# One set of statistics for two norms, and a first weight chunk split without GpSimd, in an eight-core decoder block

## The chip, the cores and the metric

The program runs on the 8 cores of one Trainium2 chip. A batch row (512 tokens of 512 features) is worked on by two cores, each of which writes one half of its tokens. The metric is the device time of the slowest core, in microseconds (us), the median over runs. Engines are named as in the profile: PE is TensorE, DVE is VectorE, ACT is ScalarE, POOL is GpSimd, SP is SyncE, which here only issues transfers.

## The reference

What matters of it, with the shapes cut:

```python
# the input norm, without gamma and beta, then a retention block of two layers:
x = x + _L0_attn_ref(_layernorm(x, axis=-1), ...)
# inside _L0_attn_ref, for layer i:
xn  = layer_norm(x, ln_gamma, ln_beta)          # EPS = 1e-5
ret = msr(xn, Wq[i], Wk[i], Wv[i], Wg[i], Wo[i], ...) + x
rn  = layer_norm(ret, ln_gamma, ln_beta)
x   = gelu(rn @ W1[i] + b1[i]) @ W2[i] + b2[i] + ret
# then a quantized expert block and a gated MLP, each behind a norm of its own
```

The first layer's `layer_norm` is so a norm of something that has just been normed. With m and v as mean and variance of the raw row, the first norm gives y = (x - m) * (v + eps)^-0.5. The mean of y is 0 and its variance v / (v + eps), so the second norm, before gamma and beta, is (x - m) * (v + eps)^-0.5 * (v / (v + eps) + eps)^-0.5.

## The kernel before, in words

Each core holds its batch row's residual in `X` (tile name `resid`, 4 tiles of 128 tokens). Rows are normed with tokens on partitions (`x_rows`), turned by TensorE with transposes, scaled by gamma and beta on ScalarE (`x_affine`), and split into a high and a low part (`x_turned`), since every fp32 product is made of three products in the fast fp32r form (`split_product`, lines 195 to 197). Weights come from DRAM in chunks of 128x2048 (`raw_in`) and are split in the same way into `w_in`: `WSPLIT` = 1024 columns by GpSimd alone (high L1517, low L1540), the rest by ScalarE (high, L804) and VectorE (low, L1029). Two chunks fit at a time.

The attention stage goes through 8 items of a chunk and a half of the tokens, in the order (0,0), (1,0), (0,1), (1,1), and so on, so that item 0 needs chunk 0 and item 1 chunk 1, both with the first half of the tokens, and item 2 is the first that needs the second half. In an item TensorE makes k and v rows, q, turns the keys (L361), makes the scores (L390), the state product of k and v (L377, only for a chunk's first half) and the gate (L887 is its SiLU on ScalarE). VectorE scales v (`v_decayed`, L1167) and makes low parts of q and k; GpSimd makes the low parts of v (L1553) and k's rows (L1559). `centre_stacked` (L1171) is a small constant, which the group norm's first matmul needs.

Nothing is scheduled: each engine runs the list written for it, in program order, and waits on counting semaphores (`SIGNALS`). Before item 0 the lists are these. SyncE issues two x tiles, chunk 0, the second half of x, six tables, chunk 1, and the first output weights. VectorE runs `first_norms`, that is statistics and rows of the input norm for tiles 0 and 1 and then again for the layer norm, the low part of chunk 0, `ln_split` and `input_stats` for the second half. GpSimd makes the powers (v + eps)^-0.5 of the norms and the first 1024 columns of chunk 0. Chunk 1 and the second half's rows are work of item 0.

```python
            for kind in ("in", "ln"):
                for t in range(HT):
                    norm_pow(kind, t, (t,))
            split_in(0)
            norm_pow("in", HT)
```

This is GpSimd's list ahead of item 0.

## Time and profile before

| | us |
|---|---|
| median of 3 runs | 534.59 (534.18 to 534.74) |
| the profiled execution's own time | 534.28 |
| span of its slowest core (core 3) | 532.4 |
| spans of all cores | 530.6 to 532.4 |
| TensorE busy on core 3 | 490.5 (92%) |
| VectorE, GpSimd, ScalarE busy | 366.0, 242.3, 205.2 |

A span runs from the first to the last instruction of a core; the run's time is somewhat longer than the span of its slowest core. Busy times overlap, and matmul records are pipelined, so a record of 0.28 us does not mean that a matmul starts only every 0.28 us.

### The profile page before, as it was taken

The numbers are of one execution on the slowest core, as the hardware profiler recorded it, in microseconds if no ns is written. First come the engines' busy times: TensorE is split into PE (matmuls) and PEld (weight loads), VectorE is DVE, ScalarE is ACT, GpSimd is POOL, SyncE is SP. The second block draws the span as 40 slices with busy tenths as digits, with TensorE's granted clock in tenths as the row PEclk, the third lists the DMA queues.
The fourth block names the chain that finished last, engine by engine and source line by source line (L and its number), as shares of the span: only waits on it lengthen the run. The fifth ranks groups of instructions, "written<-read, shape, count | busy, mean of one in ns | idle before, by whom it ended". The sixth has DMA issues, their size and how long they took to land.

```text
span 532.4 us, 8721 instructions; the slowest of 8 cores (530.6 to 532.4 us)
## 1 busy us (share of the span) xinstructions
PE 490.5 (92%) x3480; PEld 439.8 (83%) x3480; DVE 366.0 (69%) x566; ACT 205.2 (39%) x391; POOL 242.3 (45%) x181
## 2 busy tenths in 40 slices
PE   0589999999999999999999999999997788999997
PEld 0588999888899988989998889999975445999996
DVE  4777766669656266667666696496566985699883
ACT  1254544463433133444445634153221641342320
POOL 2632662683363264226726733632514601565751
PEclk9999999999999999999999999999999899899999
DMA  7602200524223020013006382212020010045421
GB/s 221 201 2 97 103 1 9 228 81 156 82 79 100 21 79 1 1 71 125 4 4 235 117 298 100 80 70 89 12 96 14 19 61 2 7 164 187 195 82 41
DMA packets 10344, 47.07 MB, mean 88 GB/s; under 512 B 1728, under 2 KB 2112, under 8 KB 5952
## 3 DMA queue, kind: packets, MB, share of 16 engines
q1 hardware_dynamic: 10016, 46.42, 24.6%
q8 instruction: 28, 0.46, 0.4%
q10 hardware_dynamic: 288, 0.09, 0.1%
q14 instruction: 12, 0.10, 0.1%
HBM read 45.99 MB, written 0.52 MB: 87 GB/s over the span
## 4 chain that ended last, share of the span: by engine, by line
PE 70%; DVE 10%; POOL 8%; issue 7%; ACT 4%; DMA 1%; SPq 0%; POOLq 0%; ACTq 0%; DVEq 0%
PE bank L195 21%; PE bank L197 20%; PE bank L196 20%; PE bank L433 2%; PE bank L390 2%; POOL w_in L1540 1%; POOL ffn_hidden L1517 1%; POOL w_in L1517 1%; DMA resid<-x_rows_dram 1%; DVE x_rows L1068 1%; POOL rstd L1526 1%; DVE stats L1055 1%; DVE w_in L1029 1%; PE bank L417 1%; POOL w_in L1531 1%
## 5 line engine op out<-in xcount | busy, mean ns | idle before, releaser
L195 PE MATMUL bank<-x_turned,w_in 128*128 128x256 f32 x528 | 151.8, 287 | 0.4 <-issue 0.4
L196 PE MATMUL bank<-x_turned,w_in 128*128 128x256 f32 x528 | 150.0, 284 | 0.0
L197 PE MATMUL bank<-x_turned,w_in 128*128 128x256 f32 x528 | 149.9, 284 | 0.0
L195 PEld LDWEIGHTS bank<-x_turned,w_in 128*128 128x128 f32 x528 | 101.8, 193 | 2.5 <-ACT x_turned L1004 0.9
L196 PEld LDWEIGHTS bank<-x_turned,w_in 128*128 128x128 f32 x528 | 101.8, 193 | 0.9
L1517 POOL TENSOR_TENSOR ffn_hidden<-hidden,one 128x512 fp32r<-128x512 f32 x41 | 49.8, 1217 | 115.1 <-ACT hidden L924 77.3
L197 PEld LDWEIGHTS bank<-x_turned,w_in 128*128 128x128 f32 x528 | 101.8, 193 | 0.0
L1029 DVE TENSOR_TENSOR ffn_hidden<-hidden,ffn_hidden 128x512 fp32r<-128x512 f32 x41 | 53.8, 1321 | 47.7 <-POOL ffn_hidden L1517 47.7
L1540 POOL TENSOR_TENSOR w_in<-raw_in,w_in 128x1024 fp32r<-128x1024 f32 x25 | 64.6, 2582 | 2.0
L195 PE MATMUL bank<-w_out,ffn_hidden 128*128 128x512 f32 x164 | 64.7, 394 | 0.0
L196 PE MATMUL bank<-w_out,ffn_hidden 128*128 128x512 f32 x164 | 64.1, 391 | 0.0
L197 PE MATMUL bank<-w_out,ffn_hidden 128*128 128x512 f32 x164 | 63.9, 390 | 0.0
L924 ACT ACTIVATE hidden<-bank,params 128x256 f32<-128x256 f32 x64 | 30.2, 473 | 73.1 <-PE bank L197 73.1
L1517 POOL TENSOR_TENSOR w_in<-raw_in,one 128x1024 fp32r<-128x1024 f32 x25 | 47.5, 1900 | 3.2 <-DVE x_turned L1029 3.2
L1029 DVE TENSOR_TENSOR w_in<-raw_in,w_in 128x1024 fp32r<-128x1024 f32 x23 | 46.0, 1999 | 1.0 <-ACT w_in L804 0.8
L195 PE MATMUL bank<-w_in,x_turned 128*128 128x256 f32 x128 | 38.4, 300 | 4.3 <-DVE x_turned L1029 4.1
L1029 DVE TENSOR_TENSOR w_out<-raw_out,w_out 128x1024 fp32r<-128x1024 f32 (+2 forms) x27 | 37.6, 1391 | 4.5 <-ACT w_out L810 4.4
L810 ACT ACTIVATE w_out<-raw_out 128x1024 fp32r<-128x1024 f32 (+2 forms) x25 | 30.0, 1200 | 27.1 <-PE bank L197 27.1
L196 PE MATMUL bank<-w_in,x_turned 128*128 128x256 f32 x128 | 36.9, 288 | 0.0
L197 PE MATMUL bank<-w_in,x_turned 128*128 128x256 f32 x128 | 36.8, 288 | 0.0
L1526 POOL TENSOR_TENSOR rstd<-var_eps,minus_half 128x2 f32<-128x2 f32 (+1 forms) x17 | 11.6, 685 | 55.0 <-DVE var_eps L1063 54.8
L197 PEld LDWEIGHTS bank<-w_out,ffn_hidden 128*128 128x128 f32 x164 | 30.8, 188 | 6.7
(201 smaller groups left out, 928.1 us busy)
## 6 DMA issues: line engine op xcount, KB each, us to landing
raw_in<-wa_mlp_dram SPq DMA_DIRECT2D x9, 1024.0 KB, 6.7
raw_in<-wa_attn_dram SPq DMA_DIRECT2D x8, 1024.0 KB, 5.8
raw_in<-wa_ffn_dram SPq DMA_DIRECT2D x8, 1024.0 KB, 8.5
raw_out<-wb_ffn_dram SPq DMA_DIRECT2D x8, 1024.0 KB, 5.8
raw_out<-wb_mlp_dram SPq DMA_DIRECT2D x9, 512.0 KB, 4.6
raw_out<-wb_attn_dram SPq DMA_DIRECT2D x8, 256.0 KB, 3.5
quant_area_attn<-quant_w_dram SPq DMA_DIRECT2D x1, 1024.0 KB, 6.7
quant_area_attn<-x_rows_dram SPq DMA_DIRECT2D x1, 1024.0 KB, 11.7
```

Source lines behind the costliest of these rows:

```text
L195: pe.matmul(out_, wh, vh, start=start, stop=False)
L196: pe.matmul(out_, wh, vl, start=False, stop=False)
L197: return pe.matmul(out_, wl, vh, start=False, stop=stop)
L390: mm = pe.matmul(bank[2 + r][:, j * HALF:HALF + j * P], kT[rows, n % 2, kp, keys], qT[rows, n % 2, qp, rest], start=(kp, qp) == (0, 0), st ...
L417: mm = pe.matmul(o[:, rest], vH[:, n % 2, t, r, :, :].rearrange("p s n -> p (s n)"), S_diag[:, r, 0, cols], start=t == 0 and h == 0, stop= ...
L433: mm = pe.matmul(bank[5][:, at_:at_ + HEAD], yT[:, r, t * P:(t + 1) * P], centre[:, :], start=True, stop=True)
L810: act.activation(WB[:, g % 2, 0, 0:n], rawB[:, g % 2, 0:n], ACT.Copy).then_inc(s["wb_hi"], 1)
L924: act.activation(hid[:, ft, :], bank[ft][:, 0:HALF], ACT.Gelu_apprx_tanh, bias=b1[:, l * CHUNKS + c, ft:ft + 1]).then_inc(s["f_gelu"], 1)
L1029: return dve.tensor_tensor(dst, full, f(hi), ALU.subtract)
L1517: return pool.tensor_tensor(hi, full, one[:, 0:1].to_broadcast([P, n]), ALU.mult)
L1526: pool.tensor_tensor(rstd[:, cols], ve[:, cols], mhalf[:, cols], ALU.pow).then_inc(s["norm_pow"], 1)
L1540: pool.tensor_tensor(WA[:, g % 2, 1, 0:WSPLIT], rawA[:, g % 2, 0:WSPLIT], f(WA[:, g % 2, 0, 0:WSPLIT]), ALU.subtract).then_inc(s["wa_lo_po ...
```

## The change

Five edits, all of them ahead of item 1 of layer 0:

1. The statistics of the raw rows serve both norms. VectorE makes v + eps, its reciprocal and v / (v + eps) + eps; GpSimd takes both to the power -0.5 in one operation; VectorE multiplies the two for `x_rows` and takes the first alone for the residual, whose rows come after `x_rows`. The second half of the tokens goes the same way, in item 0.
2. Chunk 0 is split by ScalarE (both high parts) and VectorE (both low parts).
3. GpSimd takes its part of chunk 1 ahead of item 0, once the first half of x is split, and the second half's power comes behind it.
4. ScalarE runs a SiLU of 128x1 before it waits for chunk 0.
5. `centre_stacked` is made behind the chunk 1 subtraction, and the copy of the identity for a later stage behind the second half's statistics.

```diff
             def load_in(g):
                 if g >= 2:
-                    sp.wait_ge(s["wa_lo"], g - 1)
-                    sp.wait_ge(s["wa_lo_pool"], g - 1)
+                    sp.wait_ge(s["wa_lo_rest"], g - 1)
+                    sp.wait_ge(s["wa_lo_first"], g - 1)
...
@@ -797,11 +800,19 @@
                 act.dma_start(dst, src).then_inc(s["consts_loaded"], 16)
             act.wait_ge(s["consts_set"], 5)
 
+            act.activation(table_pull[:, :], one[:, :], ACT.Silu)
+
+            def first_split_in():
+
+                act.wait_ge(s["raw_in0"], 16)
+                act.activation(WA[:, 0, 0, 0:WSPLIT], rawA[:, 0, 0:WSPLIT], ACT.Copy).then_inc(s["wa_hi_first"], 1)
+                act.activation(WA[:, 0, 0, WSPLIT:2048], rawA[:, 0, WSPLIT:2048], ACT.Copy).then_inc(s["wa_hi_rest"], 1)
...
-            split_in(0)
+            first_split_in()
...
-            def first_norms():
-
-                for kind in ("in", "ln"):
-                    for t in range(HT):
-                        if kind == "in":
-                            dve.wait_ge(s[f"x_loaded{t}"], 16)
-                        else:
-                            dve.wait_ge(s["in_rows"], t + 1)
-                        norm_stats(X, kind, t, (t,))
-                    for t in range(HT):
-                        norm_rows(X if kind == "in" else xn, X, kind, t, (t,))
-
-            def input_stats():
-                dve.wait_ge(s["x_loaded2"], 16)
-                norm_stats(resid(1), "in", HT)
-
-            def input_rows():
-                norm_rows(resid(1), resid(1), "in", HT)
-                dve.wait_ge(s["in_rows"], HT + 1)
+            def first_split_in():
+
+                dve.wait_ge(s["wa_hi_first"], 1)
+                low(WA[:, 0, 1, 0:WSPLIT], rawA[:, 0, 0:WSPLIT], WA[:, 0, 0, 0:WSPLIT]).then_inc(s["wa_lo_first"], 1)
+                split_in(0)
+
+            def input_stats(idx, src, part):
+
+                for t in part:
+                    ins = dve.bn_stats(stats[:, t, :], src[:, t, :])
+                ins.then_inc(s["norm_stats"], 1)
+                dve.wait_ge(s["norm_stats"], idx + 1)
+                for t in part:
+                    ins = dve.bn_aggr(mv[:, t, :], stats[:, t, :])
+                ins.then_inc(s["norm_aggr"], 1)
+                dve.wait_ge(s["norm_aggr"], idx + 1)
+                cols = slice(part[0], part[-1] + 1)
+                dve.tensor_scalar(in_var[:, 0, cols], mv[:, cols, 1], EPS, None, ALU.add).then_inc(s["in_eps"], 1)
+                dve.wait_ge(s["in_eps"], idx + 1)
+                dve.reciprocal(in_recip[:, cols], in_var[:, 0, cols]).then_inc(s["in_recip"], 1)
+                dve.wait_ge(s["in_recip"], idx + 1)
+                for t in part:
+                    ins = dve.tensor_scalar(in_var[:, 1, t:t + 1], mv[:, t, 1:2], in_recip[:, t:t + 1], EPS, ALU.mult, ALU.add)
+                ins.then_inc(s["norm_eps"], 1)
+
+            def input_rows(idx, src, part):
+
+                cols = slice(part[0], part[-1] + 1)
+                dve.wait_ge(s["norm_pow"], idx + 1)
+                dve.tensor_tensor(in_both[:, cols], in_rstd[:, 0, cols], in_rstd[:, 1, cols], ALU.mult).then_inc(s["in_scale"], 1)
+                dve.wait_ge(s["in_scale"], idx + 1)
+                for t in part:
+                    ins = dve.tensor_scalar(xn[:, t, :], src[:, t, :], mv[:, t, 0:1], in_both[:, t:t + 1], ALU.subtract, ALU.mult)
+                ins.then_inc(s["ln_rows"], 1)
+
+            def input_resid(idx, src, part):
+
+                dve.wait_ge(s["ln_rows"], idx + 1)
+                for t in part:
+                    ins = dve.tensor_scalar(src[:, t, :], src[:, t, :], mv[:, t, 0:1], in_rstd[:, 0, t:t + 1], ALU.subtract, ALU.mult)
+                ins.then_inc(s["in_rows"], 1)
...
@@ -1167,8 +1200,6 @@
                 dve.tensor_tensor(vdec[:, :, :, :], kv_bank[:, :, 1, :].rearrange("p t (r n) -> p t r n", r=2),
                                   dec[:, c, 0, HT * h:HT * (h + 1), :].unsqueeze(3).to_broadcast([P, HT, 2, HEAD]),
                                   ALU.mult).then_inc(s["v_decayed"], 1)
-                if n == 0:
-                    dve.tensor_scalar(centre[:, :], ident2[:, :], -1.0 / HEAD, None, ALU.add).then_inc(s["centre_set"], 1)
...
                 low(kT[:, n % 2, 1, :], bank[0][:, 0:HALF], kT[:, n % 2, 0, :]).then_inc(s["k_low"], 1)
                 if i == 0:
                     split_in(chunk_of(2 * l, SPLIT_IN_AT[i]))
-                if i == 0 and l == 0:
-                    input_rows()
+                if n == 0:
+                    dve.tensor_scalar(centre[:, :], ident2[:, :], -1.0 / HEAD, None, ALU.add).then_inc(s["centre_set"], 1)
                 elif i == 0:
                     add_out(l * NI - 1, "f_out", "f_added")
                     dve.wait_ge(s["f_added"], HT * pairs_before(l * NI))
-                if i == 0:
                     ln_stats(2 * l, 1)
...
                 if h == 0:
                     dve.wait_ge(s["st_hi"], first_half_index(n) + 1)
                     low(state[:, c % 2, :, 1, :], state_sum[:, :, :], state[:, c % 2, :, 0, :]).then_inc(s["st_low"], 1)
-                if i == 0:
+                if n == 0:
+                    input_rows(HT, resid(1), range(HT))
+                    input_resid(HT, resid(1), range(HT))
+                elif i == 0:
                     ln_rows(2 * l, 1)
...
-            first_norms()
-            split_in(0)
+            for t in range(HT):
+                dve.wait_ge(s[f"x_loaded{t}"], 16)
+                input_stats(t, X, (t,))
+            for t in range(HT):
+                input_rows(t, X, (t,))
+            for t in range(HT):
+                input_resid(t, X, (t,))
+            first_split_in()
+            ln_split(0, 0)
+            dve.wait_ge(s["x_loaded2"], 16)
+            input_stats(HT, resid(1), range(HT))
             dve.wait_ge(s["consts_loaded"], 16 * CONSTS)
             dve.tensor_copy(identb[:, :], ident[:, :]).then_inc(s["ident_copied"], 1)
-            ln_split(0, 0)
-            input_stats()
             for l in range(LAYERS):
                 for i in range(NI):
                     attn_item(l, i)
...
+            def input_pow(idx, part):
+                pool.wait_ge(s["norm_eps"], idx + 1)
+                cols = slice(part[0], part[-1] + 1)
+                pool.tensor_tensor(in_rstd[:, :, cols], in_var[:, :, cols],
+                                   mhalf[:, 0:4].rearrange("p (a t) -> p a t", a=2)[:, :, cols], ALU.pow).then_inc(s["norm_pow"], 1)
...
             def attn_item(l, i):
                 n, (c, h) = l * NI + i, ITEMS[i]
-                if i in SPLIT_IN_AT:
+                if n and i in SPLIT_IN_AT:
                     split_in(chunk_of(2 * l, SPLIT_IN_AT[i]))
...
-                if i == 0:
+                if l and i == 0:
                     norm_pow("ln", 4 * l + 2)
...
-            for kind in ("in", "ln"):
-                for t in range(HT):
-                    norm_pow(kind, t, (t,))
-            split_in(0)
-            norm_pow("in", HT)
+            for t in range(HT):
+                input_pow(t, (t,))
+            pool.wait_ge(s["ln_low"], KT // 2)
+            split_in(chunk_of(0, SPLIT_IN_AT[0]))
+            input_pow(HT, range(HT))
             for l in range(LAYERS):
                 for i in range(NI):
                     attn_item(l, i)
```

On GpSimd, from the first power to item 1's first operation, before (in_rstd and rstd are the powers, w_in<-raw_in,one a high part, w_in<-raw_in,w_in a low part, attn_work<-v_decayed_rows v's low part, attn_work<-k_rows k's):

```order
L1526 TENSOR_TENSOR rstd<-var_eps,minus_half 128x1 x4
L1517 TENSOR_TENSOR w_in<-raw_in,one 128x1024
L1540 TENSOR_TENSOR w_in<-raw_in,w_in 128x1024
L1526 TENSOR_TENSOR rstd<-var_eps,minus_half 128x2
L1517 TENSOR_TENSOR w_in<-raw_in,one 128x1024
L1540 TENSOR_TENSOR w_in<-raw_in,w_in 128x1024
L1553 TENSOR_TENSOR attn_work<-v_decayed_rows,attn_work 128x4x64
L1559 TENSOR_TENSOR attn_work<-k_rows,attn_work 128x256
L1526 TENSOR_TENSOR rstd<-var_eps,minus_half 128x2
L1546 TENSOR_TENSOR attn_work<-masked_scores,attn_work 128x384
```

and in the changed kernel:

```order
L1571 TENSOR_TENSOR in_rstd<-in_var_eps,minus_half 128x2 x2
L1557 TENSOR_TENSOR w_in<-raw_in,one 128x1024
L1586 TENSOR_TENSOR w_in<-raw_in,w_in 128x1024
L1571 TENSOR_TENSOR in_rstd<-in_var_eps,minus_half 128x4
L1599 TENSOR_TENSOR attn_work<-v_decayed_rows,attn_work 128x4x64
L1605 TENSOR_TENSOR attn_work<-k_rows,attn_work 128x256
L1592 TENSOR_TENSOR attn_work<-masked_scores,attn_work 128x384
```

Chunk 0's two operations are gone, and the second half's power has moved from ahead of chunk 1's two to behind them, and so to directly ahead of v's and k's low parts.

On VectorE, from the second half's statistics to item 1's v_decayed, before:

```order
L1167 TENSOR_TENSOR v_decayed_rows<-bank,decays 128x256
L1171 TENSOR_SCALAR centre_stacked<-ident_stacked 128x64
L1029 TENSOR_TENSOR attn_work<-bank,attn_work 128x256 x2
L1029 TENSOR_TENSOR w_in<-raw_in,w_in 128x1024
L1068 TENSOR_SCALAR resid<-resid,mean_var,rstd 128x512 x2
L1055 BN_STATS stats<-resid 128x6 x2
L1059 BN_AGGR mean_var<-stats 128x2 x2
L1063 TENSOR_SCALAR var_eps<-mean_var 128x2
L1146 TENSOR_TENSOR bank<-bank,causal 128x384
```

and in the changed kernel (attn_work<-bank are the low parts of q and k, in_both the product of the two powers):

```order
L1524 CAST ident_bf<-ident 128x128
L1200 TENSOR_TENSOR v_decayed_rows<-bank,decays 128x256
L1040 TENSOR_TENSOR attn_work<-bank,attn_work 128x256 x2
L1040 TENSOR_TENSOR w_in<-raw_in,w_in 128x1024
L1218 TENSOR_SCALAR centre_stacked<-ident_stacked 128x64
L1179 TENSOR_TENSOR bank<-bank,causal 128x384
L1189 TENSOR_REDUCE state_sum<-bank 64x64 x2
L1179 TENSOR_TENSOR masked_scores<-bank,causal 128x384
L1040 TENSOR_TENSOR attn_work<-bank,attn_work 128x384
L1040 TENSOR_TENSOR attn_work<-state_sum,attn_work 128x2x64
L1129 TENSOR_TENSOR in_both<-in_rstd 128x2
L1132 TENSOR_SCALAR x_rows<-resid,mean_var,in_both 128x512 x2
```

centre_stacked has moved from ahead of the low parts of q and k to behind the chunk's subtraction, and the resid rows and the second round of statistics no longer stand ahead of the masks.

## Rows read from the trace of the kernel before

**Rows 1.** Span and mean granted TensorE clock of single cores.

```profile
core 2: 530.6 us, clock 0.993
core 3: 532.4 us, clock 0.993
```

**Rows 2.** Timeline of core 3, start of layer 0: start us, us, engine, line, operation.

```profile
10.84 1.28 ACT L804 ACT_TABLE_LOAD   x1 [10.84 <-DMA raw_in<-wa_attn_dram]
...
12.13 1.06 ACT L804 ACTIVATE w_in<-raw_in 128x1024 fp32r<-128x1024 f32 x1
12.34 1.89 POOL L1517 TENSOR_TENSOR w_in<-raw_in,one 128x1024 fp32r<-128x1024 f32 x1
12.40 2.11 DVE L1068 TENSOR_SCALAR x_rows<-resid,mean_var,rstd 128x512 f32<-128x512 f32 x1 [0.44 <-POOL rstd L1526]
14.31 2.40 POOL L1540 TENSOR_TENSOR w_in<-raw_in,w_in 128x1024 fp32r<-128x1024 f32 x1
14.43 3.36 DVE L1029 TENSOR_TENSOR w_in<-raw_in,w_in 128x1024 fp32r<-128x1024 f32 x1
...
15.35 1.93 ACT L820 ACTIVATE x_affine<-bank,params 128x256 f32<-128x256 f32 x4 [2.17 <-PE bank L769]
...
17.85 0.41 DVE L1085 CAST x_turned<-x_affine 128x512 fp32r<-128x512 f32 x1
...
19.14 0.55 PE L195 MATMUL bank<-w_in,x_turned 128*128 128x256 f32 x1 [3.46 <-DVE x_turned L1029]
```

**Rows 3.** Core 3: a lone chunk subtraction in the timeline, small operations grouped by form.

```profile
160.33 1.23 DVE L1029 TENSOR_TENSOR w_in<-raw_in,w_in 128x1024 fp32r<-128x1024 f32 x1
...
L1063 DVE TENSOR_SCALAR var_eps<-mean_var 128x1 f32<-128x1 f32 x8 | 1.2, 154 | 0.3
```

**Rows 4.** Timeline of core 3, items 0 and 1.

```profile
22.48 0.41 PE L195 MATMUL bank<-w_in,x_turned 128*128 128x256 f32 x1
...
23.01 0.28 PE L195 MATMUL bank<-w_in,x_turned 128*128 128x256 f32 x1
...
24.68 2.18 DVE L1171 TENSOR_SCALAR centre_stacked<-ident_stacked 128x64 f32<-128x64 f32 x1
...
27.46 0.73 POOL L1559 TENSOR_TENSOR attn_work<-k_rows,attn_work 128x256 fp32r<-128x256 f32 x1
...
27.68 0.91 PE L390 MATMUL bank<-attn_work 64*128 64x256 f32 x12 [2.13 <-DVE attn_work L1029]
...
28.51 0.74 PE L377 MATMUL bank<-attn_work 128*128 128x256 f32 x4
...
36.66 0.44 PE L361 MATMUL bank<-ident,k_rows 128*128 128x128 f32 x2 [0.73 <-DVE v_decayed_rows L1167]
```

**Rows 5.** Timeline of core 2, start and item 0.

```profile
10.37 1.28 ACT L804 ACT_TABLE_LOAD   x1 [10.37 <-DMA raw_in<-wa_attn_dram]
...
17.28 0.55 PE L195 MATMUL bank<-w_in,x_turned 128*128 128x256 f32 x1 [5.43 <-DVE x_turned L1029]
...
24.89 1.05 ACT L804 ACTIVATE w_in<-raw_in 128x1024 fp32r<-128x1024 f32 x1
...
26.67 0.74 PE L377 MATMUL bank<-attn_work 128*128 128x256 f32 x4
```

**Rows 6.** Issue of chunk 1 in core 2; its us to landing, cores 2, 3.

```profile
6.35 0.59 SPq L268 DMA_DIRECT2D raw_in<-wa_attn_dram  x1
...
raw_in<-wa_attn_dram SPq DMA_DIRECT2D x1, 1024.0 KB, 12.0
raw_in<-wa_attn_dram SPq DMA_DIRECT2D x1, 1024.0 KB, 10.3
```

**Rows 7.** Timeline of core 3, 50 to 63 us, VectorE and GpSimd.

```profile
52.28 1.01 POOL L1521 TENSOR_TENSOR y_rstd<-y_var_eps,minus_half 128x4 f32<-128x4 f32 x1 [2.08 <-DVE y_var_eps L1115]
...
59.68 2.02 DVE L1029 TENSOR_TENSOR w_in<-raw_in,w_in 128x1024 fp32r<-128x1024 f32 x1
60.58 1.72 POOL L1553 TENSOR_TENSOR attn_work<-v_decayed_rows,attn_work 128x256 fp32r<-128x256 f32 x1
```

39 lines of the change are left out of this document (21 added, 18 removed).

## The prediction

> **What bounds the kernel now.** I read the cores' spans first, then TensorE's gaps in the timeline of the slowest core, then what stands before each gap. The eight spans differ by 1.8 us, and core 3 is the slowest, 532.4 [rows 1]. The reader is to see four things in the head of core 3:
>
> 1. The first weight chunk lands at 10.84; ScalarE then loads a table, 1.28 us, and only at 12.13 starts its half of the chunk [rows 2].
> 2. GpSimd takes the other half at 12.34, in two operations. VectorE's x_rows, started at 12.40, takes 2.11 us and ends when GpSimd's first operation ends; its subtraction for the chunk, started at 14.43, takes 3.36 and ends 1.1 after GpSimd's second [rows 2]. Alone the same subtraction takes 1.23 [rows 3]. The two engines exclude each other on such operands.
> 3. TensorE's product work starts at 19.14, 1.29 after VectorE's first x_turned cast [rows 2].
> 4. After item 0's products TensorE waits 2.13 us more for the key split: VectorE is inside a 128x64 operation for centre_stacked, 2.18 us, again held until GpSimd ends its subtraction for chunk 1 [rows 4].
>
> Behind this stage TensorE hardly stops, and all follows rigidly: from the state product of item 0 to the end core 3 takes 532.4 - 28.5 = 503.9 us, core 2 530.6 - 26.7 = 503.9 [rows 1, 4, 5]. So a change in the first stage is worth what it moves TensorE's work there.
>
> **The change, part by part. (a) The start.** Raw chunk 0 lands when it did, since SyncE's first twelve issues are the same. With no table load in the way ScalarE makes the high half in two copies of 1.06 [rows 2]: for core 3 they end at 11.90 and 12.96. VectorE subtracts the first 1024 columns from 11.90 (1.23, [rows 3]) and the second to about 14.36, alone, as GpSimd has no chunk work then. The four affines (1.93, [rows 2]) follow ScalarE's copies from 12.96; the first two are done by 13.9, so they hide behind the second subtraction. Then cast, low part, TensorE: 1.29 as before, so TensorE starts at 10.84 + 4.8 = 15.65, 3.5 earlier. The norm is not in the way: tile 1's x_rows waited until 12.40 behind a second round of statistics. The single round adds a second small operation, a reciprocal and a product, each near the 0.15 us of the row [rows 3], and saves the round; it is ready near 10.5, and the transposes (they took 1.1 a tile) end before ScalarE's 12.96. The residual rows, two of 0.54, fall into VectorE's wait for 11.90. In core 2 the chunk lands at 10.37: start at 15.17 against 17.28, 2.1 earlier [rows 5]. The gain differs by core, because before the late cores were late by their x rows, and now all hang on the landing of the chunk.
>
> **(b) The gap before the scores.** centre_stacked moves behind the chunk's subtraction, so q and k splits are no longer held. In core 3 what remains between the key transposes and the scores is ScalarE's copy and VectorE's subtraction, 0.8 to 0.9 of the former 2.13. That is 1.2 more: scores at 23.3 against 27.68.
>
> **(c) GpSimd's new order, the term that I think decides.** It no longer splits chunk 0, and takes chunk 1 as soon as this has landed and the first x is split. Behind chunk 1 stand, in this order, the power for the second half's statistics (now 128x4), v's low part and k's low part, and the state product of item 0 waits for the last. Before, the power stood ahead of the chunk. For core 2: chunk 1 is issued at 6.35 and lands 12.0 later, at 18.35 [rows 6]. Its two operations take 1.97 + 2.40 = 4.37 [rows 2], so they end at 22.7. The 128x4 power, 1.01 [rows 7], ends at 23.8. v low and k low take 0.73 each [rows 4], pitch 0.7, so k low would end at 25.2. But VectorE's own subtraction for chunk 1 comes due in between: ScalarE's copy of it started 7.6 after TensorE's start (24.89 - 17.28) and takes 1.05 [rows 5], so it is ready at 15.17 + 7.6 + 1.05 = 23.8. A waiting VectorE gets in at GpSimd's next boundary: later in the trace v's low part takes 1.72 in place of 0.73 because of just such a subtraction, which began at 59.68 [rows 7]. So k low ends 1.0 to 1.1 later, at 26.3, and the state product starts at 26.3 against 26.67 before [rows 5]: of the 2.1 gained at the start only 0.35 is left in core 2. The bounds of this term are 0 (no meeting on the pair) and 1.1 (one whole subtraction); I take 1.1, since ready time and boundary are within 0.1 and k low is still to come in either order.
>
> In core 3 chunk 1 lands 10.3 after its issue [rows 6], 1.7 sooner than in core 2, so the same chain, which there meets no pending subtraction, ends near 24, and the scores end at 24.2: 28.51 - 24.3 = 4.2 gained at the state product [rows 4].
>
> **(d) Item 1.** Before the key transposes of item 1 TensorE idles 0.73, as VectorE is late with v_decayed [rows 4]. VectorE loses a pair of statistics and a pair of resid rows ahead of item 0's masks, and gets the resid rows, 2 x 0.54, behind x_rows. The first weighs more, so I take the 0.7 as gained; bounds 0 and 0.73. The wait behind it (for y_rows) follows v_decayed and stays.
>
> **(e) Nothing.** The table load before the first gate SiLU lay in ScalarE's idle time. The tiny SiLU with its load runs before 3 us, when ScalarE waits for the chunk until 10.84. Chunk 2 is requested some 3 us earlier, and isn't needed for 40 us.
>
> **Sum.** Core 2: 0.35 + 0.7 = 1.1, span 530.6 - 1.1 = 529.5. Core 3: 4.2 + 0.7 = 4.9, span 527.5. Cores whose chunk 1 lands late now set the end, and core 2 is the one with the latest. The profiled execution took 534.28, 1.88 over its slowest span, so 529.5 becomes 531.4. It was 0.31 below the median of the runs, so on their scale 531.7. I say **531.6**, 3.0 less than 534.59.
>
> **Rivals.**
> - *The chain on GpSimd bites, without the meeting.* Nothing delays v low and k low: core 2's state product starts at 25.25, its span is 528.5, the time 530.6. For it: the two times are within 0.1 us of each other. Against: VectorE needs only one of two boundaries.
> - *The head sets it all.* If chunk 1 lands everywhere as in core 3, all cores gain like core 3 and the slowest stands near 527.5: 529.7. For it: core 3's landing, 10.3 us after the issue; against: core 2's 12.0 [rows 6].
> - *TensorE's clock.* In the head the granted clock reads full, but the products run at the pace of the lower level, 1.2 GHz, in records of 0.41 us against 0.28 later, at 2.4 GHz [rows 4]. The slow ones are the first of the program, after a wait of over 3 us; the wait of 2.13 was followed by fast ones. Core 2's wait before the state product grows to about 2.6 us. If the clock falls in it, a slow stretch like the first (19.14 to 22.9, half of it lost) costs 1.6 to 2: 533.4. The Trainium skill (TensorE: Matmul & The Clock Gate, section "Why this matters for your kernels") says that an idle gap between bursts, if long enough, takes the clock back to half; the trace agrees for the start, and its gap of 2.13 was too short. Between the two lies 2.6, nearer to the one that did no harm.
> - *The other sign: chunk 1 later.* Chunk 2's load is now issued before chunk 1 has landed everywhere. In core 2 every us that chunk 1 is late is a us of TensorE. Taking half of the bandwidth from 14 to 18.35 would push the landing by 2.2: 533.8. To be slower by over 1.07 the landing would have to slip by 4.0, beyond 22.3: 535.7. Against: loads issued back to back landed in order.
> - *The change doesn't act.* If chunk 0's landing were later by what is saved: 534.6. Nothing speaks for it.
>
> **How the numbers follow.** Chances: 0.42 for the forecast (own range 530.9 to 532.3), 0.24 without the meeting, 0.13 the head alone, 0.13 clock or a landing up to 2 us later (532.4 to 533.5), 0.05 no effect or a slip near 3, 0.03 slower. The range from 529.5 to 533.3 holds the first four less their tails. Faster by over 0.2% (1.07 us, about what a measurement can tell) means below 533.5: 0.92. Same 0.05, slower 0.03.
>
> **What would show it.** (a) one table load less, ScalarE's first copy at the chunk's landing, TensorE's first product 4.8 after it in every core; (b) centre_stacked at 0.1 us and no wait for it; (c) the state product's wait ending on GpSimd's k low, later in cores whose chunk 1 lands later, and v low or k low stretched to 1.7 in some; (d) no or a shorter wait at item 1's key transposes. Wrong would be: a first product more than 5.5 after the landing, a wait for chunk 1's weights before item 1, slow products after item 0, or spans that keep their old order.

## The result, and the profile after

The changed kernel took 532.82 us (median of 14 runs, 532.00 to 534.03) against 534.38 of the kernel before on the same chip; the ratio is 0.9973, interval 0.9967 to 0.9980. That is 1.6 us faster by the medians and 1.4 by the ratio. The forecast was 3.0, to 531.6. The sign, the start and the chain on GpSimd came as said; about half of the gain is missing. In some executions the cores of a die run in a slower state at a lower granted clock; the medians include these, the ratios leave them out, so where the two differ the ratio counts.

The spans by core of the changed kernel, which answer to [rows 1]:

```profile
core 2: 527.1 us, clock 0.997
core 3: 530.5 us, clock 0.990
```

Core 2 gained 3.5 us, core 3 1.9. Over the eight cores of the two profiled executions the mean span fell by 2.9 us (531.3 to 528.3), the slowest by only 1.9. A program on eight cores is as long as its slowest, so here spread costs time. Of the 2.9 us about 1.0 is not from the start at all, but from the last part of the program (last section).

The start in core 3 (timeline; start us, us, engine, line, operation, idle before and releaser), beside [rows 2]:

```profile
1.66 1.28 ACT L803 ACT_TABLE_LOAD   x1 [1.66 <-PEq L1739]
2.95 0.20 ACT L803 ACTIVATE table_pull<-one 128x1 f32<-128x1 f32 x1
...
10.24 1.06 ACT L808 ACTIVATE w_in<-raw_in 128x1024 fp32r<-128x1024 f32 x1 [7.09 <-DMA raw_in<-wa_attn_dram]
...
11.33 2.36 DVE L1040 TENSOR_TENSOR w_in<-raw_in,w_in 128x1024 fp32r<-128x1024 f32 x2 [1.08 <-ACT w_in L808]
...
14.90 0.55 PE L200 MATMUL bank<-w_in,x_turned 128*128 128x256 f32 x1 [4.38 <-DVE x_turned L1040]
```

The copy starts at the landing, the two subtractions take 2.36 together, and the first product comes 4.66 after the landing. Now what stands ahead of the state product of item 0 in the same core. GpSimd's and VectorE's answers to [rows 4, 7], then TensorE's:

```profile
18.57 1.89 POOL L1557 TENSOR_TENSOR w_in<-raw_in,one 128x1024 fp32r<-128x1024 f32 x1 [10.01 <-DMA raw_in<-wa_attn_dram]
20.55 2.37 POOL L1586 TENSOR_TENSOR w_in<-raw_in,w_in 128x1024 fp32r<-128x1024 f32 x1
22.88 1.00 POOL L1571 TENSOR_TENSOR in_rstd<-in_var_eps,minus_half 128x4 f32<-128x4 f32 x1
23.85 0.74 POOL L1599 TENSOR_TENSOR attn_work<-v_decayed_rows,attn_work 128x256 fp32r<-128x256 f32 x1
24.55 1.70 POOL L1605 TENSOR_TENSOR attn_work<-k_rows,attn_work 128x256 fp32r<-128x256 f32 x1
...
24.43 1.24 DVE L1040 TENSOR_TENSOR w_in<-raw_in,w_in 128x1024 fp32r<-128x1024 f32 x1 [0.83 <-ACT w_in L815]
```

```profile
23.75 0.91 PE L393 MATMUL bank<-attn_work 64*128 64x256 f32 x12 [1.38 <-DVE attn_work L1040]
26.39 0.72 PE L380 MATMUL bank<-attn_work 128*128 128x256 f32 x4 [1.74 <-POOL attn_work L1605]
...
41.12 0.44 PE L443 MATMUL bank<-ident,y_rows 128*128 128x128 f32 x2 [1.03 <-DVE y_rows L1154]
```

Chunk 1 releases GpSimd at 18.57. Five instructions later k low is done at 26.25, 1.70 long because VectorE's subtraction got in at 24.43. The state product follows at 26.39. Four cores (0, 3, 4, 7) look like this; the other four (1, 2, 5, 6) have k low at 0.73 and no wait there. They have another meeting instead. There chunk 1 landed early enough that GpSimd was at work on it when VectorE came to its small operations, and VectorE's copy of the identity, which edit 5 put there, is held until GpSimd's second operation on the chunk ends: 2.03 to 2.04 us against 0.22 in the late four. `v_decayed` stands behind the copy, so TensorE waits for it ahead of the key transposes (0.93, 0.71, 1.13 and 0.17 us in cores 1, 2, 5 and 6), and then 1.02 ahead of the scores. Core 1, VectorE and then TensorE:

```profile
20.20 2.04 DVE L1524 CAST ident_bf<-ident 128x128 bf16<-128x128 f32 x1
...
22.62 0.44 PE L364 MATMUL bank<-ident,k_rows 128*128 128x128 f32 x2 [0.93 <-DVE v_decayed_rows L1200]
24.09 0.91 PE L393 MATMUL bank<-attn_work 64*128 64x256 f32 x12 [1.02 <-DVE attn_work L1040]
```

The last row of core 3 is the mark that I use below, the **first turn back** (of y_rows, for item 0). The distance from the state product to it leaves out how late the state product itself is. It was 14.6 in the kernel before (14.7 in one core); there core 3's state product started at 28.51 [rows 4], and:

```profile
43.09 0.44 PE L440 MATMUL bank<-ident,y_rows 128*128 128x128 f32 x2 [1.16 <-DVE y_rows L1121]
```

Now it is 13.6 in cores 2 and 6, and 14.7 to 15.0 in the six others. What divides them is the granted clock. Windows of core 3, then core 1, then core 2 (stretch, length, PE busy, granted clock, DMA share, GB/s):

```profile
25.00:28.00 3.00, 1.60 (x13) 0.98 0.00 0
28.00:31.00 3.00, 3.00 (x16) 0.50 0.03 5
```

```profile
25.00:28.00 3.00, 3.00 (x17) 0.61 0.02 5
```

```profile
25.00:28.00 3.00, 3.00 (x27) 1.00 0.02 5
28.00:31.00 3.00, 3.00 (x27) 1.00 0.02 5
```

In core 3 TensorE ran at the lower of its two levels (1.2 GHz, 0.50) for three microseconds behind its two waits, and core 1 behind its own two; in core 2 it stayed at 2.4. Before, all cores stood at 1.00 there.

### The profile page after: what moved, and what is told of

It reads as the page before. It is cut to its first block, busy times and chain, and to the rows that moved or that the text cites. A ratio compares the mean times of both kernels' runs of the same rounds, so it can differ in the third digit from the quotient of the medians.

```text
span 530.5 us, 8717 instructions; the slowest of 8 cores (525.8 to 530.5 us)
## 1 busy us (share of the span) xinstructions
PE 492.5 (93%) x3480; PEld 442.3 (83%) x3480; DVE 360.3 (68%) x566; ACT 204.9 (39%) x392; POOL 237.3 (45%) x176
## 4 chain that ended last, share of the span: by engine, by line
PE 70%; POOL 9%; DVE 7%; issue 7%; ACT 3%; DMA 2%; SPq 1%; POOLq 0%; ACTq 0%; DVEq 0%
PE bank L200 21%; PE bank L202 20%; PE bank L201 20%; DMA raw_in<-wa_attn_dram 2%; PE bank L436 2%; POOL w_in L1586 2%; PE bank L393 2%; POOL w_in L1557 1%; POOL ffn_hidden L1557 1%; PE bank L420 1%; POOL w_in L1577 1%; POOL y_rstd L1561 1%; SPq L289 1%; PE bank L380 1%; PE bank L443 1%
## 5 line engine op out<-in xcount | busy, mean ns | idle before, releaser
L1586 POOL TENSOR_TENSOR w_in<-raw_in,w_in 128x1024 fp32r<-128x1024 f32 x24 | 62.2, 2591 | 1.9
L1557 POOL TENSOR_TENSOR w_in<-raw_in,one 128x1024 fp32r<-128x1024 f32 x24 | 45.6, 1901 | 13.2 <-DMA raw_in<-wa_attn_dram 10.0
L1040 DVE TENSOR_TENSOR w_in<-raw_in,w_in 128x1024 fp32r<-128x1024 f32 x24 | 44.5, 1859 | 2.8 <-ACT w_in L815 1.7
L200 PE MATMUL bank<-w_in,x_turned 128*128 128x256 f32 x128 | 39.1, 306 | 5.2 <-DVE x_turned L1040 5.1
L1040 DVE TENSOR_TENSOR w_out<-raw_out,w_out 128x1024 fp32r<-128x1024 f32 (+2 forms) x27 | 37.6, 1391 | 4.5 <-ACT w_out L821 4.4
L201 PE MATMUL bank<-w_in,x_turned 128*128 128x256 f32 x128 | 37.7, 295 | 0.0
L202 PE MATMUL bank<-w_in,x_turned 128*128 128x256 f32 x128 | 37.7, 294 | 0.0
L202 PEld LDWEIGHTS bank<-w_out,ffn_hidden 128*128 128x128 f32 x164 | 30.8, 188 | 6.7
L200 PEld LDWEIGHTS bank<-w_out,ffn_hidden 128*128 128x128 f32 x164 | 30.9, 188 | 6.0 <-issue 0.4
```

The source lines that it names most:

```text
L200: pe.matmul(out_, wh, vh, start=start, stop=False)
L201: pe.matmul(out_, wh, vl, start=False, stop=False)
L202: return pe.matmul(out_, wl, vh, start=False, stop=stop)
L1040: return dve.tensor_tensor(dst, full, f(hi), ALU.subtract)
L1557: return pool.tensor_tensor(hi, full, one[:, 0:1].to_broadcast([P, n]), ALU.mult)
L1586: pool.tensor_tensor(WA[:, g % 2, 1, 0:WSPLIT], rawA[:, g % 2, 0:WSPLIT], f(WA[:, g % 2, 0, 0:WSPLIT]), ALU.subtract).then_inc(s["wa_lo_fi ...
```

## The experiments

**Theory:** item 1 did give back its wait, but the changed kernel has two waits close together (in the late four cores 1.38 ahead of the scores and 1.7 to 2.3 ahead of the state product; in cores 1 and 5 0.93 and 1.13 ahead of the key transposes and 1.02 ahead of the scores), and behind them the clock falls, which takes 1.1 to 1.4 us. **Rivals:** the fall costs nothing, since others are waited for anyway; the waits themselves come from something else than chunk 1's chain and its meeting with VectorE; the head sets it all. In the table "back" is the first turn back, earliest and latest of the eight cores of the profiled execution, and "fell" the cores whose granted clock was under 0.9 in a window of 25 to 31 us. Each kernel was timed against the kernel before, whose medians were 534.4 to 534.7.

| kernel | us | ratio, interval | state product | back | fell |
|---|---|---|---|---|---|
| changed | 532.82 | 0.9973, 0.9967 to 0.9980 | 24.1 to 26.4 | 37.7 to 41.1 | 6 |
| changed, again | 533.22 | 0.9980, 0.9968 to 0.9991 | 24.4 to 26.0 | 38.0 to 41.9 | 5 |
| power first | 534.81 | 1.0003, 0.9993 to 1.0012 | 24.7 to 26.8 | 38.3 to 42.5 | 5 |
| no meeting | 531.71 | 0.9953, 0.9939 to 0.9967 | 24.5 to 26.0 | 39.0 to 40.7 | 3 |
| kept busy | 532.30 | 0.9955, 0.9942 to 0.9968 | 25.3 to 26.8 | 39.0 to 40.4 | 0 |
| early chunk 1 | 528.48 | 0.9895, 0.9878 to 0.9912 | 22.8 to 24.4 | 36.4 to 38.1 | 0 |
| no tiny SiLU | 530.74 | 0.9933, 0.9920 to 0.9947 | 24.8 to 26.2 | 38.4 to 40.9 | 1 |
| GpSimd takes half of chunk 0 | 532.91 | 0.9965, 0.9951 to 0.9978 | 25.7 to 27.3 | 39.7 to 40.9 | 1 |
| before, early chunk 1 | 534.84 | 1.0003, 0.9993 to 1.0013 | 26.7 to 29.2 | 41.5 to 44.1 | 2 |
| later chunk 1 | 533.44 | 0.9977, 0.9964 to 0.9991 | 24.8 to 27.2 | 38.4 to 42.8 | 5 |
| early chunk 1, no tiny SiLU | 529.94 | 0.9935, 0.9913 to 0.9957 | 24.0 to 25.7 | 37.6 to 39.3 | 0 |
| early chunk 1, chunk 0 sooner | 531.68 | 0.9952, 0.9937 to 0.9967 | 26.7 to 27.5 | 40.3 to 41.1 | 0 |
| early chunk 1, k low delayed | 533.71 | 0.9987, 0.9979 to 0.9996 | 25.7 to 27.2 | 41.3 to 42.2 | 8 |

**1. The power ahead of chunk 1.**

```diff
+            input_pow(HT, range(HT))
             pool.wait_ge(s["ln_low"], KT // 2)
             split_in(chunk_of(0, SPLIT_IN_AT[0]))
-            input_pow(HT, range(HT))
```

> GpSimd's small power for the second half of x stands ahead of chunk 1 in its queue instead of behind it; nothing else differs from the changed kernel. The chain theory (the state product of item 0 waits for chunk 1's landing plus GpSimd's five instructions, and VectorE's subtraction of chunk 1 meets them): the late cores (0, 3, 4, 7) start v low at about 22.9 us, right behind chunk 1's low part, k low is done at about 24.5, as VectorE's subtraction begins, so the two no longer meet; the state product starts at 25.0 to 25.3 instead of 26.3, the first turn back 1 to 1.2 earlier, and if the shorter wait also spares the clock of TensorE, 1 more. Time 0.6 to 1.8 us under the changed kernel's 532.8: 531.0 to 532.2. The rival that the wait costs nothing (the gate and item 1 wait for something else anyway): the state product moves, the first turn back does not, 532.8. The rival of the clock alone: the granted clock of 25 to 31 us stays below 0.9 in the late cores although the wait is shorter, and under half a microsecond comes back.

It lost 2.0 us instead, 1.6 by the ratios. GpSimd and TensorE in core 3:

```profile
18.97 1.01 POOL L1571 TENSOR_TENSOR in_rstd<-in_var_eps,minus_half 128x4 f32<-128x4 f32 x1 [9.64 <-DVE in_var_eps L1122]
...
24.24 1.71 POOL L1599 TENSOR_TENSOR attn_work<-v_decayed_rows,attn_work 128x256 fp32r<-128x256 f32 x1
```

```profile
26.77 1.19 PE L380 MATMUL bank<-attn_work 128*128 128x256 f32 x4 [2.68 <-POOL attn_work L1605]
...
42.47 0.44 PE L443 MATMUL bank<-ident,y_rows 128*128 128x128 f32 x2 [1.03 <-DVE y_rows L1154]
```

The power waited for VectorE's statistics until 18.97, later than chunk 1's landing, and chunk 1 stood behind it: its first instruction began at 18.8 to 20.0 where it had begun at 17.0 to 18.6. I had taken the statistics as ready from the order in the program. So the edit made the chain longer where it was to make it shorter. Core 3 shows longer chain, longer wait and lower clock together, and takes 15.7 from state product to turn back, 2.1 over 13.6; but the clock fell in five cores, not in more than before, and the three cores whose wait for k low was only 0.36 to 0.61 kept their clock and take 13.6.

**2. No meeting.** VectorE's subtraction of chunk 1 stands behind the two maskings.

```diff
-                if i == 0:
+                if i == 0 and n:
                     split_in(chunk_of(2 * l, SPLIT_IN_AT[i]))
...
                     mask_scores(n, 1)
+                    if n == 0:
+                        split_in(chunk_of(0, SPLIT_IN_AT[0]))
```

> VectorE's subtraction of chunk 1 is moved from behind the key's low part to behind the two maskings of item 0; GpSimd's order is the changed kernel's. The meeting theory: k low on GpSimd takes 0.73 again instead of 1.70 in the late cores, and their state product starts at 25.3 instead of 26.3; the subtraction now runs at 28 to 30 us and must not hold the products of item 1, which begin at about 31. Time 532.0, or 531.2 if the clock comes back too. The rival that the stretched k low is not due to VectorE: it stays at 1.7 and nothing moves, 532.8. A rival with a loss: the moved subtraction delays the diagonal's low part and item 1, 533.3 or more.

k low is 0.71 to 0.77 in all eight cores, which shows that VectorE had stretched it; core 3's state product moves to 25.29, with its chunk landing as late as before. But the moved subtraction is now late for item 1. TensorE in core 3:

```profile
25.29 0.71 PE L380 MATMUL bank<-attn_work 128*128 128x256 f32 x4 [1.11 <-POOL attn_work L1607]
28.41 0.39 PE L200 MATMUL bank<-w_in,x_turned 128*128 128x256 f32 x1 [0.97 <-DVE w_in L1040]
```

So 1.1 is won and 0.97 lost. The five cores that kept their clock take 14.5 from state product to turn back, the three in which it fell 14.9 to 15.0: here the fall costs only 0.4 to 0.5, since the slower products use up the wait for the subtraction (none is left in cores 0 and 1, 0.19 in core 4). The time is still 1.1 us under the changed kernel's, by the ratios; that the clock falls in three cores and not in six may be the reason, but this run doesn't separate it.

**3. Kept busy.** Ten filler products in the two waits, four ahead of the scores, six ahead of the state product.

```diff
+                if n == 0:
+                    pe.wait_ge(s["ident_copied"], 1)
+                    keep_running(bank[7], 4)
                 scores(n)
...
+                if n == 0:
+                    keep_running(bank[7], 6)
                 if h == 0:
                     key_state(n)
```

> The changed kernel with ten filler products on TensorE (bf16, 512 columns, into a bank that is free there, read by nobody): four ahead of the scores of item 0, six ahead of its state product. Every wait keeps its releaser. In the late cores the fillers fit into the waits (1.4 and 2.0 us), in the early ones they add up to 1.3 us ahead of the state product. The clock theory: the granted clock of 25 to 31 us is 1.00 in all cores (now 0.6 to 0.8 in six of eight), the late cores lose nothing and gain 1.0 to 1.5 up to the first turn back (from 41.1 to about 39.8), and since the late cores set the time as often as the others, the time falls by 0.3 to 1.2, to 531.6 to 532.5. The rival that the clock is no matter (the fall shows, but the stretch waits for VectorE and ScalarE anyway): the clock reads 1.00 and the first turn back stays at 41.1, 532.8. The loss: if the fillers cost more than they cover, 533.5.

Core 3, TensorE's clock windows and then its rows:

```profile
25.00:28.00 3.00, 1.99 (x14) 1.00 0.00 0
28.00:31.00 3.00, 3.00 (x27) 1.00 0.02 5
```

```profile
26.79 0.71 PE L380 MATMUL bank<-attn_work 128*128 128x256 f32 x4 [1.01 <-POOL attn_work L1610]
...
40.39 0.44 PE L443 MATMUL bank<-ident,y_rows 128*128 128x128 f32 x2 [1.17 <-DVE y_rows L1159]
```

The clock reads 1.00 in all eight cores, and the state product is 13.6 to 13.7 ahead of the turn back in all of them. Core 3's state product is 0.4 later than in the changed kernel and its turn back 0.7 earlier. This decides against the rival that the fall costs nothing in this kernel. In time it is worth 1.0 us by the ratios, with intervals that overlap at their ends (up to 0.9968, from 0.9967); all eight cores of the profiled execution have the longer last part of the last section. The page "TensorE: Matmul & The Clock Gate" of the Trainium skill, section "Why this matters for your kernels", advises to leave no long idle gaps between bursts. The fillers agree with it, but in the changed kernel two shorter waits were enough, and no single one of them was over 2.28 us.

**4. Chunk 1 requested early.**

```diff
             load_in(0)
+            load_in(1)
             sp.dma_start(X[:, HT:TT, :], x_rows[:, HT:TT, :]).then_inc(s["x_loaded2"], 16)
...
-            load_in(1)
             load_out(0)
```

> The request for chunk 1 is issued right behind that for chunk 0, ahead of the second half of x and the tables, so it lands earlier and they later. The chain theory: chunk 1 lands before GpSimd asks for it (about 16 us in all cores), GpSimd's five instructions end before v high is there, no core waits for the state product behind the scores, it starts at 24.0 to 24.8 in all, and the fall of the clock is gone in the late cores: 531.0 to 531.8. The rival that the landing itself is not what matters but contention: chunk 0 lands later by up to 0.5 us because chunk 1 shares the engines, or the tables of decays land after the first v rows and hold v decayed at 20 us: then the start is late by as much, 532.8 to 533.8.

The best kernel of the study, 528.48, beyond the best expectation. GpSimd and TensorE in core 3:

```profile
15.34 1.89 POOL L1557 TENSOR_TENSOR w_in<-raw_in,one 128x1024 fp32r<-128x1024 f32 x1 [7.03 <-DVE x_turned L1040]
```

```profile
23.84 0.74 PE L380 MATMUL bank<-attn_work 128*128 128x256 f32 x4
...
37.46 0.44 PE L443 MATMUL bank<-ident,y_rows 128*128 128x128 f32 x2 [1.16 <-DVE y_rows L1154]
```

GpSimd no longer waits for a transfer but for the x split; the state product waits for nothing, 2.55 earlier than 26.39, and 13.6 later comes the turn back, 3.7 earlier than 41.12. The spans of the eight cores lie within 1.7 us of each other.

**5. No tiny SiLU.**

```diff
-            act.activation(table_pull[:, :], one[:, :], ACT.Silu)
```

> The changed kernel without the tiny SiLU at the start, so ScalarE's table is loaded when chunk 0 has landed, ahead of its first copy. The theory that the late cores wait for chunk 1's chain (landing, GpSimd's two long instructions, power, v low, k low): the first product comes about 1.3 us later in all cores (near 16.3 instead of 15.0), but the state product of the late cores stays at 26.3, as the start that is lost is taken out of its wait of about 2 us; only the early cores lose. The shorter waits also spare the clock in some cores, so the first turn back of the slowest cores moves by under 0.5 and the time stays within 0.5 of 532.8. The rival that the whole head sets the end: state product, first turn back and time all 1.3 later, 534.1. A mark for the clock: fewer than six cores show a granted clock under 0.9 between 25 and 31 us.

I expected no change, and it is 2 us **faster** than the changed kernel, although its first product comes at 15.9 to 17.3, 1.6 later on the mean. GpSimd, VectorE and TensorE in core 3:

```profile
24.54 0.74 POOL L1603 TENSOR_TENSOR attn_work<-k_rows,attn_work 128x256 fp32r<-128x256 f32 x1
...
25.39 1.23 DVE L1038 TENSOR_TENSOR w_in<-raw_in,w_in 128x1024 fp32r<-128x1024 f32 x1 [0.83 <-ACT w_in L813]
```

```profile
25.54 0.74 PE L380 MATMUL bank<-attn_work 128*128 128x256 f32 x4
```

Chunk 1 lands when it did (GpSimd's first instruction on it at 18.40). What depends on TensorE's start moves: ScalarE's copy of chunk 1 and VectorE's subtraction are a microsecond later, and k low, at 24.54 as before, is finished when VectorE comes. The later start removes the meeting and with it the wait for k low, in all eight cores, and the clock falls in one instead of six. That one is core 7, by the other pair: its identity copy is held for 2.03, and TensorE waits 1.18 ahead of the key transposes and 1.02 ahead of the scores. The gain is one of spread: over all runs the mean core is only 0.6 us shorter than in the changed kernel (527.9 against 528.6), the slowest 1.8 (529.3 against 531.1). I had argued that the lost start would be taken out of the wait, leaving 26.3; I had not seen that the two instructions meet only because the start is early.

**6. GpSimd takes the first half of chunk 0 again.**

```diff
-            first_split_in()
+            split_in(0)
...
                 input_pow(t, (t,))
+            split_in(0)
             pool.wait_ge(s["ln_low"], KT // 2)
```

(the first pair in ScalarE's and in VectorE's program)

> The changed kernel with the first half of chunk 0 rounded and subtracted by GpSimd again (two instructions of about 1.9 and 2.4 us), ScalarE and VectorE doing the other half as before the change. The start theory (ScalarE's two copies and VectorE's two subtractions take 4.65 from landing to the first product; GpSimd's pair takes 4.3 plus what the affine work behind it needs): the first product comes 0.3 to 1.5 later than 15.0. The chain theory: GpSimd is free again at about 14.7, before chunk 1 lands at 17 to 18.5, so the state product of the late cores stays at 26.3 and the time within 0.5 of 532.8. The rival that the head sets all: 533.3 to 534.3.

The time is as the chain theory said, but not by its way: the first product is 2.0 later than in the changed kernel on the mean of the cores, no core waits for k low, and the clock falls in one (core 3, with 0.92 ahead of the key transposes and 1.02 ahead of the scores). The slowest spans end up equal by other terms. So in this kernel the new split of chunk 0 moves the first product, and no difference in time is shown: what it brings is spent in front of the state product and behind it.

**7. The kernel before with chunk 1 early** (the edit of 4 on the kernel before).

> The kernel before, with the request for chunk 1 issued right behind that for chunk 0 and nothing else changed. The chain theory says that the early chunk 1 is worth much only behind the changed start: before the change no core waits for k low behind the scores, so the state product follows the scores as before (26.5 to 28.5) and the gain is at most what chunk 1's landing takes from GpSimd's and VectorE's work ahead of v low (under 0.5): time 534.0 to 534.6. The rival that an early chunk 1 is worth 4 us by itself, whatever the start: 530.5. The loss: the second half of x lands later and its statistics hold v decayed, 535 or more.

No gain, 1.0003. Two cores (0 and 2) now show the wait of 1.8 for k low and the fall; the others show neither, though core 5 is 2.5 us late from its first product on. And here the fall costs nothing: cores 0 and 2 take 14.6 and 14.7 from state product to turn back, as every core did before (the other six cores here take 14.6 to 14.9). The kernel before has a wait of 0.73 ahead of item 1's key transposes, and in these two cores it is gone, taken up by the slow products. So the rival that others are waited for anyway holds for this kernel and fails for the changed one, where item 1 has no such wait left. The early chunk is worth 4.2 us behind the changed start and nothing without it.

**8. Chunk 1 later.**

```diff
-            load_in(1)
             load_out(0)
+            load_in(1)
```

> The changed kernel with the request for chunk 1 issued behind that for the first output weights (256 KB), so it lands some 0.7 to 1.5 us later. The chain theory: GpSimd's first instruction on chunk 1 starts at 18 to 20 in all cores, every core becomes a late one with k low stretched to 1.7, the state product follows at landing plus 7.7 (26.5 to 27.5), all eight cores show the lower clock behind it, and one or two a fall of twice the length: first turn back 41.3 to 42.5, time 533.3 to 534.5. The rival that chunk 1's landing has no part in it: 532.8.

The transfer was only later in part: GpSimd began on it at 17.9 to 19.4, and five cores wait 1.9 to 3.4 us for the state product, not eight. The time is within the expected bounds, but the interval overlaps that of the changed kernel, so of the time nothing is shown. The cores show more: in core 7 with a wait of 3.39 state product and turn back stand 15.7 apart, in cores 0, 3 and 4 with 0.5 they stand 13.6 apart.

**9. The changed kernel again**, because of experiment 5.

> The changed kernel itself once more, beside the others of this call. It was 0.9973 of the kernel before, and without its tiny SiLU 0.9933: if that difference is real and not one of the chip or the day, it gives 0.9967 to 0.998 again here (532.7 to 533.4).

0.9980. Its interval is clear of the 0.9933 without the tiny SiLU.

**10. Early chunk 1 without the tiny SiLU.**

> Chunk 1 requested early and no tiny SiLU: the fourth corner beside the changed kernel (0.9973), the one without the tiny SiLU (0.9933) and the one with the early chunk 1 (0.9895). The theory that the early table load is worth its 1.3 us wherever nothing waits for chunk 1, and is turned into a longer wait and a lower clock where something does: the first product at 16.2 to 16.8, the state product and the first turn back 1.3 to 1.6 later than with the early chunk and the SiLU, no core with a granted clock under 0.9 behind it, time 529.8 to 530.3 (0.991 to 0.992), so the SiLU is worth 1.5 here and costs 2 in the changed kernel. The rival that the tiny SiLU costs time in itself (another table load, a moved start of ScalarE): this kernel is faster than 528.5.

By the medians 1.5 us slower than with it, as expected; the intervals lie only just apart (0.9912 and 0.9913). The first products come at 15.7 to 16.3 against 14.3 to 15.2. So one and the same line costs 2 us with the late chunk 1 and brings about 1.5 with the early one.

**11. Early chunk 1, chunk 0 requested ahead of x's second tile.**

> The order of requests is first x tile, chunk 0, second x tile, chunk 1, second half of x: chunk 0 is requested one transfer of 256 KB earlier than with the early chunk 1 alone. If chunk 0's landing sets the first product (landing plus 4.65), it comes up to 0.8 earlier and the time is 527.7 to 528.5. If the second x tile now lands so late that its transposes and affines end behind chunk 0's two copies (rival), the first product comes 0.5 to 1.5 later: 529 to 530.

The rival holds, with more than its price. In core 3 chunk 0 lands at 10.0, no sooner than the 9.7 of the early chunk 1 alone, and x's second tile only at 10.7, where its statistics had started at 6.0, so transposes and affines follow behind, and the first product comes at 17.6 to 18.2. Asking for chunk 0 0.5 us sooner did not land it sooner; it only made the tile behind it late.

**12. Early chunk 1, with two small powers put on GpSimd ahead of k low.**

```diff
+                if n == 0:
+                    for j in range(2):
+                        pool.tensor_tensor(idle_pow[:, j, :], phalf[:, :], phalf[:, :], ALU.pow)
                 if h == 0:
                     pool.wait_ge(s["kr_hi"], first_half_index(n) + 1)
```

> The kernel with the early chunk 1, and two small powers (1.0 us each, results read by nobody) put on GpSimd between v low and k low of item 0: k low ends 2.0 later in all cores, so the state product waits 1.2 to 1.9 us behind the scores where it waited for nothing, and nothing else differs. The clock theory: the granted clock of 25 to 31 us falls under 0.9 in most cores, and in them the first turn back comes later by the wait plus 1.1 (2.3 to 3.0 later than the 37.3 of the early chunk 1); time 528.5 plus 2.3 to 3.0, so 530.8 to 531.5. The rival that the fall is only seen and costs nothing: later by the wait alone, 529.8 to 530.4. The rival that the fall needs the late chunk and not the wait: the clock stays 1.00 and the time is 529.8 to 530.4.

Core 3: GpSimd; TensorE; its clock.

```profile
22.71 2.88 POOL L1606 TENSOR_TENSOR idle_pow<-plus_half 128x4 f32<-128x4 f32 x2
```

```profile
26.43 1.20 PE L381 MATMUL bank<-attn_work 128*128 128x256 f32 x4 [2.69 <-POOL attn_work L1609]
...
41.30 0.44 PE L444 MATMUL bank<-ident,y_rows 128*128 128x128 f32 x2 [1.16 <-DVE y_rows L1155]
```

```profile
25.00:28.00 3.00, 1.57 (x7) 0.66 0.00 0
```

The pair took 2.88, not 2.0, as VectorE's subtraction got in, so the wait is 2.7 in every core, and the clock falls in all eight. From state product to turn back they take 14.9 to 15.9, 1.3 to 2.3 over 13.6. A wait of 2.7 us has cost 5.2 us of time (533.71 against 528.48), more than the 2.3 to 3.0 expected. On the mean of the cores the state product is 2.8 later, the turn back 4.5 and the end 5.0: 2.8 is the wait, 1.7 the fall, and about 0.6 neither but the step near 455 us that is told below, in five cores against two with the early chunk 1 alone. With experiment 3, which fills the wait, and this one, which makes it where chunk 1 is early, waits close together are shown as the fall's cause.

## Why the prediction was half right

**(a) The start: right.** Landing plus 4.65 in all cores, forecast 4.8; 14.90 and 14.88 in cores 3 and 2 instead of 15.65 and 15.17, because the chunk also landed at 10.2.

**(b) The gap before the scores: right in kind.** centre_stacked is out of it. The gap is 1.02 or 1.38 by core, forecast 0.8 to 0.9; experiment 4 has the 1.38 too, so chunk 1's late landing has no part in it. By the forecast's own terms core 3's scores were to start at 27.68 - 3.5 - 1.2 = 23.0 and not at 23.3, which changed nothing in the sum for core 2; they started at 23.75. What it overlooked is that the identity copy, moved by the same edit, was held in the same way as centre_stacked had been: in cores 1, 2, 5 and 6 it brought a new wait ahead of the key transposes.

**(c) GpSimd's order: right.** In three of the four late cores the state product is at 26.3 to 26.4, in the fourth at 25.8, all with k low at 1.70; forecast 26.3. Only the names differ. I took core 2 as the late one from a single execution; in the changed kernel it is now this core, now another, and core 3, forecast at 24.3, was late this time.

**(d) Item 1: the gain is there, 1.0 instead of 0.7** (14.6 to 13.6), above the bound of 0.73; what gave the other 0.3 is not shown. And the six cores whose clock fell did not keep the gain.

**The clock: the step that failed.** I named it as a rival, with a price of 1.6 to 2, and gave it small weight because one wait of 2.13 had done no harm, "nearer to the one that did no harm". I weighed the wait before the state product alone. Ahead of it, only 0.9 us of scores apart, stands the other one of 1.38, and in four cores the granted clock fell with this pair. In cores 1 and 5 it fell with no wait at the state product at all, behind a pair that the forecast did not have (0.93 and 1.02, 1.13 and 1.02), so the wait for k low is not what a fall needs. It cost 1.1 to 1.4 in each of six cores. The working for core 2 ended at 26.3 and then 13.9 to the turn back, 40.2; core 3 made 26.39 and 14.73, 41.12, and its span is 530.5 against the 529.5 forecast for the slowest. That is 1.0 of the 1.2 us missing at 532.8. The four late cores waited for k low all the same, so the 1.1 of the fall is the part of it that the forecast had left out. For the rest I have only the spread: over the 14 runs the slowest core was at 531.1 on the mean, when the mean core was at 528.6. The forecast also took the rest of the program as rigid (503.9 us from the state product on); from the first turn back on five of the eight cores took 1.5 us less than before, which helps the mean but not core 3.

**(e) "Nothing": wrong for the tiny SiLU.** Its 1.3 us were counted in the start, and behind a chain that starts at chunk 1's landing a start is no gain. Experiment 5 shows that in this kernel it costs 2 us, by the meeting and by the clock. The rival without the meeting was priced at 1.0 less; experiment 2 confirms the 1.1 at the state product, and shows that the wait must go somewhere.

The 14 profiled executions together show this: the clock fell in 36 of 112 cores, each with two waits of 0.9 us or more close together, and in no core with one wait alone (1.2 to 1.4 in all eight cores with the early chunk 1, up to 2.15 before). It fell in all 28 cores with 1.7 or more at the state product. Shorter pairs went either way: 0.92 and 1.02 fell in one kernel, 0.91 and 1.02 did not in another (experiments 6 and 2, cores 3 and 7). What decides there stays open, and so does whether 1.7 at the state product alone would be enough, as no run had it without the wait ahead of the scores.

## What to carry to other kernels

An earlier start is worth only what the next late arrival leaves of it; look for the transfer that lands next and what is queued behind it, and move that in the same edit (here 1.4 us with the change, 5.6 with change and request together, nothing with the request alone, by the ratios). Price a new wait of TensorE with the clock behind it, looking at the waits that stand close together, ask whether a later wait would take up the slow products, and on several cores price the slowest, not the mean. An operation that is moved away from one meeting can walk into another, as the identity copy did here. Two instructions that exclude each other can be set apart or brought together by any shift of either, so an edit that delays one can win.

## What the runs showed of the hardware

- **Who gets in.** When VectorE's subtraction becomes ready while GpSimd works through its queue, it is let in at the next boundary and GpSimd's following instruction takes its own time plus about one: 0.73 became 1.70 (k low), 1.71 (v low, experiment 1). The other way round, VectorE's identity copy took 2.04 instead of 0.22 beside GpSimd's subtraction. The page "SBUF — State Buffer" of the Trainium skill, section "Who interferes with whom", calls the port pair that VectorE and GpSimd share an exclusive lock, and says that a VectorE instruction with two inputs in SBUF, as the subtraction is, contends with a GpSimd instruction that reads SBUF; the traces agree.
- **Price of a fall.** Between state product and turn back it took 1.1 to 1.5 us where the clock was low for about 3 us, and 2.1 to 2.3 in the cores where the low stretch was longer (granted clock 0.59, 0.50, 0.77 in three windows in a row in experiment 1, core 3). Where a wait followed in the same stretch it cost less: 0.4 to 0.5 in experiment 2, with a wait of 0.97, and nothing in experiment 7, with one of 0.73.
- **A second step, apart from the change.** From the first turn back to the end nearly every core takes either about 487.9 or about 489.4 us. In the kernel before all eight cores took the second, in the changed one five of eight the first. The difference is a late fall of the clock near 455 us in dense products (changed kernel, core 2: 0.56 in 452 to 454, with TensorE busy throughout). It is there in 56 of the 112 cores, and these take 489.0 to 491.0; the 56 without it take 487.6 to 488.3. Another fall, near 412 us, where TensorE waits anyway (core 0: 0.62 in 412 to 414), stands in cores of both groups, 36 of the slower and 47 of the faster, so it does not make the difference. What brings the late fall is not known. It makes 1.5 us of difference between cores of one run.
